# A routed expert layer on one core: the order of the first pairs, the grouping, and the final sum

### What is the reference?

```python
# x: [2, 512, 256]; 64 experts of width 176, top 6; shared experts of width 352
def layernorm(x): return (x - mean(x)) / sqrt(var(x) + 1e-5)

def attn(x):                       # W_act, W_val, W_rec
    ct = concat([shifted(x), x], -1)
    z = sigmoid(relu(ct @ W_act.T)).reshape(B, T, C // 2, 2)
    re, im = z / cummax(abs(z), axis=1)
    kv = complex_cumulative_product(re, im)
    r = sigmoid(relu(ct @ W_rec.T))
    return kv @ W_val.T * r ** 4

def ffn(x):                        # gate_w, experts_w1, experts_w2, shared_gate_up, shared_down
    probs = softmax(x @ gate_w.T)
    topk_w, topk_idx = top_k(probs, 6)
    topk_w = topk_w / sum(topk_w)
    combine = sum(one_hot(topk_idx, 64) * topk_w)
    y = silu(x @ experts_w1[e].T) @ experts_w2[e].T          # for every expert e
    g, u = split(x @ shared_gate_up.T)
    return sum_e(y * combine) + (silu(g) * u) @ shared_down.T

x = x + layernorm(attn(layernorm(x)))
x = x + layernorm(ffn(layernorm(x)))
```

### What was edited?

In the loop, pairs 2 to 4 are worked on alone with the turn of the next pair's rows behind their own first product, and their output behind that; before, the next pair's turn came first and the output of pair 2 and 3 came one pair later. Groups of two now run over pairs 5 to 26 (before 4 to 25); the first group turns the rows of the next one behind its products. A drain of TensorE signals only the first three pairs. VectorE's steps follow, and its computation of the weights begins with the first group. At the end, choice 2 is loaded whole once slots 62 and 63 have landed, and the four partial loads carry choices 0 and 1 alone. VectorE takes the statistics of the next pair of tiles before it refines the roots of the last, and x is added to tiles 0 to 5 by GpSimd instead of VectorE.

```diff
--- before.py
+++ after.py
@@ -260,13 +260,14 @@
         y_ps = sem("y_ps")
         y_done = sem("y_done")
         scat = [sem(f"scat{j}") for j in range(8)]
-        ya_in = {k: sem(f"ya_in{k}") for k in range(LOW, TOPK)}
+        ya_in = {k: sem(f"ya_in{k}") for k in range(2, TOPK)}
         yb_in = [sem(f"yb_in{p}") for p in range(4)]
         wk_done = sem("wk_done")
         diag_done = sem("diag_done")
         diag3_done = sem("diag3_done")
         high_done = sem("high_done")
         sum_ps = sem("sum_ps")
+        fin_pool = sem("fin_pool")
         fin_dve = sem("fin_dve")
         out_done = sem("out_done")
 
@@ -341,7 +342,7 @@
             at = T * n if n < 3 else (3 * T + width * (n - 3)) % (4 * T)
             return gsil[0:SC[n % 3][1], at:at + width]
 
-        QUADS = (4, 26)
+        QUADS = (5, 27)
         LATE = 4
         EXTRA_AT = 22
         in_loop = {13 + 14 * n // 5: 2 * RING + n for n in range(E // 2 - 2 * RING)}
@@ -499,13 +500,18 @@
 
             landed(complete(4) + 1, complete(3))
             sp.dma_start(ya[3], yr[:, 3]).then_inc(ya_in[3], 16)
-            landed(complete(3) + 1, NB - 1)
+            landed(complete(3) + 1, complete(2))
+            sp.dma_start(ya[2], yr[:, 2]).then_inc(ya_in[2], 16)
+            landed(complete(2) + 1, NB - 1)
             for p in range(4):
-                sp.dma_start(yb[:, :, 2 * p:2 * p + 2, :], yr[:, 0:LOW, 2 * p:2 * p + 2, :]).then_inc(yb_in[p], 16)
+                sp.dma_start(yb[:, 0:2, 2 * p:2 * p + 2, :], yr[:, 0:2, 2 * p:2 * p + 2, :]).then_inc(yb_in[p], 16)
 
             outv = out.rearrange("(c p) d -> p c d", p=P)
             for k in range(4):
-                sp.wait_ge(fin_dve, k + 1)
+                if k < 3:
+                    sp.wait_ge(fin_pool, 2 * k + 2)
+                else:
+                    sp.wait_ge(fin_dve, 1)
                 sp.dma_start(outv[:, 2 * k:2 * k + 2, :], work[:, 2 * k:2 * k + 2, :]).then_inc(out_done, 16)
             sp.wait_ge(out_done, 64)
 
@@ -586,6 +592,9 @@
                 pool.wait_ge(token_done, s // 2 + 1)
                 pool.indirect_dma_start(y_rows, bass.IndirectOffsetOnAxis(ap=token_i[:, s % 32:s % 32 + 1].bitcast(U32), axis=0),
                                         yS[:, s % 8, :], None).then_inc(scat[s % 8], 16)
+            for c in range(6):
+                pool.wait_ge(norm_act, 11 + c)
+                pool.tensor_tensor(work[:, c, :], work[:, c, :], x_sb[:, c, :], ALU.add).then_inc(fin_pool, 1)
 
 
         @block.scalar
@@ -1032,7 +1041,7 @@
 
             def alone(t):
 
-                return t < QUADS[0]
+                return t < 3
 
             def weights(s):
 
@@ -1063,12 +1072,10 @@
                         at = PK * k + 2 * P + r
                         mm = pe.matmul(h_b[t % 2][r:r + n, 2 * P:3 * P], w[:, at:at + n],
                                        xT[:, t % 4, i, k, :], start=(k == 0), stop=(k == KC - 1))
-                if not alone(t):
+                if alone(t):
+                    arrived(h_ps)
+                else:
                     mm.then_inc(h_ps, 1)
-                else:
-                    arrived(h_ps)
-                    if t > 1:
-                        arrived(tx_ps)
 
             def output(*ts):
 
@@ -1100,9 +1107,9 @@
                     for k in range(KC):
                         at = C * i + P * k
                         mm = pe.transpose(x_b[t % 2][:, at:at + P], src[:, P * k:P * k + P], ident[:])
-                if t < 3 and halves[-1] == 1:
+                if alone(t) and halves[-1] == 1:
                     arrived(tx_ps)
-                elif t > QUADS[0]:
+                elif not alone(t):
                     mm.then_inc(tx_ps, 1)
 
             pe.wait_ge(rank_read, 3)
@@ -1122,22 +1129,24 @@
             turn_rows(2)
             output(1)
             for t in range(2, QUADS[0]):
-                turn_rows(t + 1)
                 main(t)
                 rest(t)
-                if t > 2:
-                    output(t - 1)
+                turn_rows(t + 1)
+                output(t)
             turn_rows(QUADS[0] + 1)
-            output(QUADS[0] - 1)
             for a in range(*QUADS, 2):
-                turn_rows(a + 2)
-                turn_rows(a + 3)
+                if a > QUADS[0]:
+                    turn_rows(a + 2)
+                    turn_rows(a + 3)
                 main(a)
                 main(a + 1)
                 rest(a)
                 rest(a + 1)
                 if a > QUADS[0]:
                     output(a - 2, a - 1)
+                else:
+                    turn_rows(a + 2)
+                    turn_rows(a + 3)
             for t in range(QUADS[1], NP):
                 if t > QUADS[1] and t + 1 < NP:
                     turn_rows(t + 1)
@@ -1185,10 +1194,13 @@
             pe.wait_ge(ya_in[3], 16)
             for c in range(2, NT):
                 pe.matmul(in_sum(c), diag3(c), ya[3][:, c, :], start=False, stop=False)
+            pe.wait_ge(ya_in[2], 16)
+            for c in range(2, NT):
+                add_rows(2, c, ya[2][:, c, :])
             for p in range(1, 4):
                 pe.wait_ge(yb_in[p], 16)
                 for c in (2 * p, 2 * p + 1):
-                    for k in BY_PE:
+                    for k in BY_PE[1:]:
                         mm = add_rows(k, c, yb[:, k, c, :])
                 mm.then_inc(sum_ps, 1)
 
@@ -1608,17 +1620,12 @@
             take_output(1)
             for t in range(2, QUADS[0]):
                 take_rows(t + 1)
-                for n in range(2 * t - 8, 2 * t - 6):
-                    if n >= 0:
-                        weigh(n)
-                if t > 2:
-                    take_output(t - 1)
+                take_output(t)
             take_rows(QUADS[0] + 1)
-            take_output(QUADS[0] - 1)
             for a in range(*QUADS, 2):
                 take_rows(a + 2)
                 take_rows(a + 3)
-                for n in range(2 * a - 8, min(2 * a - 4, 4 + 3 * TOPK)):
+                for n in range(2 * (a - QUADS[0]), min(2 * (a - QUADS[0]) + 4, 4 + 3 * TOPK)):
                     weigh(n)
                 if a > QUADS[0]:
                     take_output(a - 2)
@@ -1664,12 +1671,6 @@
                 dve.tensor_copy(ya[5], work[:]).then_inc(o_y, 1)
                 dve.wait_ge(o_y, E * NT + 2)
 
-            def final_add(p):
-
-                cs = slice(2 * p, 2 * p + 2)
-                dve.wait_ge(norm_act, 12 + 2 * p)
-                dve.tensor_tensor(work[:, cs, :], work[:, cs, :], x_sb[:, cs, :], ALU.add).then_inc(fin_dve, 1)
-
             def add_choice(k, of):
 
                 settle()
@@ -1686,18 +1687,28 @@
                                               ALU.mult, ALU.add))
             dve.wait_ge(ya_in[3], 16)
             add_choice(3, lambda c: ya[3][:, c, :])
+            dve.wait_ge(ya_in[2], 16)
+            add_choice(2, lambda c: ya[2][:, c, :])
             dve.wait_ge(yb_in[0], 16)
-            for k in BY_PE:
+            for k in BY_PE[1:]:
                 add_choice(k, lambda c: yb[:, k, c, :])
             settle()
-            for p in range(4):
-                if p:
-                    dve.wait_ge(sum_ps, p)
+            def spread_of(p):
+
                 stats_of(in_sum if p else in_work, (2 * p, 2 * p + 1))
                 variances(2 * p, 2)
-                if p:
-                    final_add(p - 1)
-                sharpen(9 + p, 2 * p, 2, shifts=(p < 3))
+
+            spread_of(0)
+            sharpen(9, 0, 2)
+            dve.wait_ge(sum_ps, 1)
+            spread_of(1)
+            dve.wait_ge(sum_ps, 2)
+            spread_of(2)
+            sharpen(10, 2, 2)
+            dve.wait_ge(sum_ps, 3)
+            spread_of(3)
+            sharpen(11, 4, 2)
+            sharpen(12, 6, 2, shifts=False)
             for c in (6, 7):
                 mark(dve.tensor_scalar(work[:, c, :], in_sum(c), mv[:, c, 0:1], rstd[:, c:c + 1],
                                        ALU.subtract, ALU.mult))
```

### Where does the old version spend its time?

One profiled execution on the slowest core, in us unless ns is written; L12 is line 12 of the kernel. 1 busy time (PEld: TensorE's weight loads), 2 busy tenths in 40 slices (PEclk: granted clock), 3 DMA queues, 4 the chain that ended last, 5 costly groups with the idle time before them and its releaser, 6 DMA issues.

```text
span 259.7 us, 4379 instructions
## 1 busy us (share of the span) xinstructions
PE 229.5 (88%) x1427; PEld 176.6 (68%) x1427; DVE 177.2 (68%) x569; ACT 86.9 (33%) x216; POOL 120.5 (46%) x141
## 2 busy tenths in 40 slices
PE   5899999888489899995999999999999999989590
PEld 5784778643147666563688888788888787668470
DVE  3879999999999873584498888534544443653675
ACT  2599552359223324710011111133333221140031
POOL 8000000027757777777753666545555774650000
PEclk9999999889989999999999999999999999999898
DMA  6999999999943333546899999999879584495913
GB/s 202 378 373 369 371 347 386 421 416 416 419 156 119 116 119 131 187 163 202 239 306 405 288 286 401 361 335 396 326 256 352 202 265 149 175 333 188 377 40 121
DMA packets 34983, 72.00 MB, mean 277 GB/s; under 512 B 4560, under 2 KB 24592, under 8 KB 34576
## 3 DMA queue, kind: packets, MB, share of 16 engines
q1 hardware_dynamic: 29392, 55.68, 61.4%
q0 software_dynamic: 5568, 16.03, 16.3%
HBM read 44.89 MB, written 26.80 MB: 276 GB/s over the span
## 4 chain that ended last, share of the span: by engine, by line
PE 46%; POOL 16%; DMA 16%; issue 9%; DVE 8%; PEld 1%; SPq 1%; ACT 1%; PEldq 0%; POOLq 0%; ACTq 0%; DVEq 0%
POOL x_slots L551 15%; PE bank L1085 8%; PE bank L1054 8%; DMA early<-x_slots 6%; PE bank L1081 5%; PE bank L1064 5%; DMA x_slots<-rows,slot_i 4%; PE bank L1156 4%; PE bank L1102 3%; PE bank L841 3%; PE bank L824 3%; PE bank L832 3%; DMA w_all<-y_rows 2%; DMA y_rows<-zbuf,token_i 2%; PE bank L814 1%
## 5 line engine op out<-in xcount | busy, mean ns | idle before, releaser
L587 POOL DMA_INDIRECT y_rows<-zbuf,token_i x66 | 64.9, 983 | 43.1 <-DVE zbuf L1597 30.0
L551 POOL DMA_INDIRECT x_slots<-rows,slot_i x48 | 47.7, 993 | 66.8 <-DVE slot_i L1387 50.8
L1597 DVE COPY zbuf<-bank 128x256 f32<-128x256 f32 x66 | 24.9, 419 | 42.8 <-PE bank L1085 41.8
L740 ACT ACTIVATE sgu_sb<-bank 128x256 f32<-128x256 f32 x33 | 12.7, 385 | 93.0 <-PE bank L1064 79.8
L1085 PE MATMUL bank<-w_all,sgu_sb 128*128 128x256 f32 x128 | 33.4, 396 | 0.0
L1054 PE MATMUL bank<-work,w_all 128*128 128x128 f32 x256 | 32.2, 275 | 0.0
L1054 PEld LDWEIGHTS bank<-work,w_all 128*128 128x128 f32 x256 | 30.5, 192 | 0.9 <-issue 0.8
L874 PE MATMUL bank<-x2nT,sgu_sb 128*128 128x256 f32 (+3 forms) x72 | 24.8, 487 | 6.2 <-DVE nt L1528 3.6
L1085 PEld LDWEIGHTS bank<-w_all,sgu_sb 128*128 128x128 f32 x128 | 22.6, 189 | 9.2 <-issue 7.0
L1581 DVE COPY work<-bank 128x512 f32<-128x512 f32 x33 | 22.4, 683 | 6.9 <-PEq L770 6.3
L874 PEld LDWEIGHTS bank<-x2nT,sgu_sb 128*128 128x128 f32 (+1 forms) x72 | 12.8, 187 | 16.7 <-issue 12.5
(11 more groups left out here) (237 smaller groups left out, 365.2 us busy)
## 6 DMA issues: line engine op xcount, KB each, us to landing
w_all<-pairs SPq DMA_DIRECT2D x32, 752.0 KB, 10.7
x_slots<-hidT SPq DMA_DIRECT2D x8, 1152.0 KB, 12.6
early<-x_slots SPq DMA_DIRECT2D x64, 144.0 KB, 6.6
w_all<-y_rows SPq DMA_DIRECT2D x3, 1024.0 KB, 5.6
w_all<-y_rows SPq DMA_DIRECT2D x4, 768.0 KB, 6.9
y_rows<-zbuf,token_i POOLq DMA_INDIRECT x66, 5.5
x_sb<-x SPq DMA_DIRECT2D x4, 256.0 KB, 4.7
out<-work SPq DMA_DIRECT2D x4, 256.0 KB, 2.1
```

What stands on the lines that cost most here:

```text
L551: return pool.indirect_dma_start(x_slots, bass.IndirectOffsetOnAxis(ap=slot_i[:, c, k:k + 1], axis=0), rows[:, c, :], None)
L587: pool.indirect_dma_start(y_rows, bass.IndirectOffsetOnAxis(ap=token_i[:, s % 32:s % 32 + 1].bitcast(U32), axis=0), yS[:, s % 8, :], None) ...
L1597: dve.tensor_copy(yS[:, s % 8, :], y_b[s % 4][:, 0:C]).then_inc(y_done, 1)
```

### What were the times without the change?

| what | us |
|---|---|
| time, median of 3 runs | 259.42 (257.99 to 260.24) |
| profiled execution, own time | 261.69 |
| profiled execution, span | 259.7 |
| TensorE busy | 229.5 (88% of the span) |
| VectorE busy | 177.2 (68%) |
| GpSimd busy | 120.5 (46%) |
| ScalarE busy | 86.9 (33%) |
| mean granted clock of TensorE | 0.977 of full |
| loads of one whole choice (1,024 KB), issue to landing, median | 5.6 |
| loads of three choices for two tiles (768 KB), issue to landing, median | 6.9 |
| scatters to y_rows, issue to landing, median | 5.5 |
| loads of a slot's rows (144 KB), issue to landing, median | 6.6 |

### What was predicted before the run?

The prediction took the kernel's middle as bound by TensorE, with waits at the loop's start and the end. 0.8 + 2.7 - 0.3 - 0.3 = 2.9 us less than 259.4 gave 256.5 us, range 253.5 to 259.3.

### Did it help?

The edit cost 2.3% of the run time.

The changed kernel takes 265.81 us (median, 264.53 to 267.76), the kernel before 260.08 us (257.99 to 264.25) over the same number of runs. The ratio is 1.0231 with a 95% interval of 1.0186 to 1.0275: the change makes the kernel slower by 2.3%. The profiled execution took 265.11 us with a span of 263.3 us, against 261.69 and 259.7 before.

What follows compares the result with a forecast made beforehand.

Steps and rivals of the forecast that it cites:

- the order of the pairs: Start of the expert loop: pair 2's matmuls use TensorE's 2.43 us wait for pair 3's rows; net gain about 0.8 us.
- a shorter sum behind the last load: At the end, TensorE does 12 of 36 matmuls in idle time, finishing at 250.3 instead of 253.02; gain 2.7 us.
- VectorE's roots: Behind the last matmul VectorE loses one 0.69 us add, gains root 11's four small steps (about 0.8); loss about 0.3 us.
- GpSimd's adds: Its two last adds run beside VectorE's end; if slow, they delay the last store by up to 1 us, on average 0.3.
- The load of choice 2: At the end, it can start at 233.8, behind choice 3's load, and should be there near 240 us.
- The forecast stall: In the loop, turns 9 and 10 need loads whose tokens were read only four to six us before; stall 1 to 2 us.

### Why was the prediction wrong?

The forecast was 256.5 us, faster by 2.9 us: 0.8 from the order of the pairs, 2.7 from a shorter sum behind the last load, less 0.3 for VectorE's roots and 0.3 for GpSimd's adds. The kernel became slower by 2.3%, 265.8 us against 260.1.

**The main cause: GpSimd was given the last work but one, and an engine's work is over only when its closing drain is.** GpSimd's drain at the end of the program ended 8.0 us behind its last instruction. Before, that instruction was the last scatter, issued at 231.02 us; the drain was over at 240.6 us, hidden under the final sum, which went on for another 16.5 us. The change put six adds of x on GpSimd, the last of which ended at 255.02 us, so the drain ended at 263.0 us, while the last store had landed and SyncE was through at 259.3 us: 3.7 us at the very end with every engine idle. The forecast priced "GpSimd's adds run beside VectorE's end" at 0.3 us, by what the stores wait for. That step failed: it asked who waits for the adds, and not what GpSimd itself still had to do behind them. The proof is in four runs. A memset of a single column on GpSimd, 0.10 us long and waited for by nobody, added to the kernel before behind VectorE's last add, made SyncE wait 6.0 us at the end and the kernel slower by 1.8% (0.8 to 2.9). The same memset, placed 9.6 us ahead of the end of that add, left that wait at 0.2 us (0.7% slower, 0.2 to 1.3). The six adds alone, without any other part of the change, made it slower by 2.6% (1.8 to 3.5). With the adds back on VectorE and the rest of the change kept, the ratio fell from 1.0231 to 1.0056 (0.9996 to 1.0116). The two memsets show the mechanism in their traces, the other two runs that this part carries the loss.

**The term of 2.7 us for TensorE's sum came out in size by luck, and it was off the path.** The forecast had TensorE do 12 of its last 36 matmuls early, in time that was idle, and end its last matmul at 250.3 us; it ended at 249.75, 3.3 us earlier than before. Two things helped that the forecast did not have: the last scatter landed 3.07 us behind its issue instead of 5.58, so that the last loads were issued 2.1 us earlier than before, and the 36 matmuls took 8.06 us at a granted clock of 1.00, where the forecast took 0.27 us each from a stretch at 0.65 and 0.93 (9.74 us).

The step that failed is that the end moves with TensorE. Behind the last matmul VectorE had 4.1 us of work before; now it had 7.2 us, because it was the slower of the two: 2.5 us for a pair of tiles (statistics, add, root), against 1.8 us for eight matmuls. With choice 2 loaded whole as the only change, VectorE's last add ended 5.6 us behind the last matmul, and the measured time did not fall (1.0063, 1.0019 to 1.0108). The trace of the kernel before had this limit in it: VectorE waited 1.53 us for TensorE ahead of the second pair's statistics and 0.23 us ahead of the third's, 1.8 us in all. That was the room in that execution, and it was less than 2.7. It came with the low clock: in the kernel with only the pairs reordered, whose sum is the old one, the 36 matmuls took 8.04 us and VectorE waited for none of them, so there a faster sum had nothing to give.

**The load of choice 2 started on time and came late.** It was issued at 233.99 us (233.8 forecast) but there at 241.69, not near 240. The forecast allowed the load 6.2 us, and it took 7.7: in this execution the load of choice 3 had been issued only 1.4 us ahead of it (at 232.61 us, where it was 227.97 before) and the four partial loads followed from 234.59. For VectorE this mattered more: its first partial load, 8.3 us behind its issue, set the start of its last stretch at 242.92 us.

**The 0.3 us for the new order of statistics and roots was too small.** The forecast put this at one add less and four small steps more. But the statistics of tiles 6 and 7 were ready at 251.8 us, and their first root stands in ScalarE's program behind the scaling of tiles 4 and 5, which had to wait for VectorE's root of those tiles; VectorE then sat idle for 1.24 us ahead of the last root, and just as long with the adds given back to it. Before, 0.51 us lay between these steps, and an add of x filled it. GpSimd's adds also stretched VectorE's small steps beside them: the step that adds epsilon took 0.54 and 0.50 us instead of 0.17, products of two columns 0.58, 0.65 and 0.24 instead of 0.16. With the adds on VectorE all of these were 0.15 to 0.17 us again. Each of the five ended within 0.04 us of the end of a GpSimd add; so did all six that were stretched (0.40 to 0.50 us) in the kernel where only the adds had been moved. What such a step lost was the rest of the add beside it. From the timeline of the changed kernel:

```profile
251.07 1.40 POOL L597 TENSOR_TENSOR work<-work,x_sb 128x256 f32<-128x256 f32 x2 [1.87 <-ACT work L612]
251.32 0.50 DVE L1236 TENSOR_SCALAR ve<-mv 128x2 f32<-128x2 f32 x1
...
251.91 0.58 DVE L1243 TENSOR_TENSOR nt<-nt,ve 128x2 f32<-128x2 f32 x1
```

The two adds end at 251.79 and 252.47, the two steps at 251.82 and 252.49.

The Trainium skill's GPSIMD Engine Reference, Specifications, says that GpSimd's access to SBUF is shared with VectorE, with contention for VectorE instructions that read two SBUF inputs or use a two-port mode; the trace agrees for the products, which have two inputs. The step that adds epsilon has one; in which mode it ran no run here shows. The stretching cost about 1.7 us of VectorE's time, nearly as much as the adds it had been relieved of (three of 0.69 us), so from the first partial load to the last add VectorE took 14.1 us with GpSimd's help and 14.3 without.

**The order of the pairs.** The forecast was that pair 2's matmuls would fill TensorE's wait of 2.43 us for the rows of pair 3, less a stall of 1 to 2 us at turns 9 and 10, 0.8 us in all. The wait fell to 0.66 us. The forecast stall did not come: at turns 9 and 10 TensorE waited 0.35 us, and that for a copy of VectorE. A stall of 1.19 us for rows stood at turn 12 instead, at 145 us, and was absent in the trace with this part alone. The changed kernel's loop ended at 229.45 us, 0.4 us later than before, but it had turned pair 2's rows 1.5 us later (116.10 against 114.62 us): from there to the end of the last output it took 113.4 us instead of 114.4, and 112.6 with this part alone. The time with this part alone was the same (1.0006, 0.9955 to 1.0057). A gain of 0.8 us lies inside that interval; the traces speak for it, the times neither show nor refute it.

What stays open: the 0.56% that is left with the adds back on VectorE has an interval that reaches zero, and a kernel with an added early memset and no visible wait differed from the kernel before by 0.72% too. No cause for it is claimed. Nor is all of the loss traced: the 3.7 us of waiting for the drain are 1.4% of the time, while the whole change cost 2.3% (1.9 to 2.8) and the six adds alone 2.6% (1.8 to 3.5).

### What carries over to other kernels?

Before giving an engine its first work near the end of a program, look at what that engine does at the closing line, in the waits of SyncE's queue and in the drains there: here GpSimd's last instruction had to end 8 us ahead of the last store's landing to be free. Adds as short as 0.7 us are then dearer than on the busy engine they were taken from. And when the engine that seems to set the end is made faster, take as the gain only the idle time that the next engine has left in the same stretch: here 1.8 us of waits in one trace and none in another, not the 2.7 us taken from TensorE.

### What was not expected of the hardware?

The length of GpSimd's drain hardly depends on what came last. Measured from the end of the last instruction it ran 8.0 us behind a memset of 0.10 us (twice: 8.13 us in all) and behind an add of 0.72 us (twice: 8.995 and 8.993 us from its start, about 1 us ahead of that end), and 8.4 to 9.2 us behind a scatter (the four kernels with nothing on GpSimd behind its last scatter). The drains of TensorE, VectorE and ScalarE ended within 0.1 us of the end of their last work. Whether it is this long only in programs whose GpSimd has issued scatters was not tried.

In the two kernels that hold GpSimd's adds the scatters to y_rows take 0.969 to 0.970 us (median; the shortest 0.963) on GpSimd, though all of them run before the first add; in the six without them it is 0.960 (the shortest 0.954):

```profile
L593 POOL DMA_INDIRECT y_rows<-zbuf,token_i x66: 964/970/1414, 122.3 to 231.5; - x66
```

The scatters to x_slots show the same (0.969 and 0.970 against 0.960 and 0.961) and lie on the chain that ended last; there are 48 of them, which makes about 0.4 us. Why was not found.

A GpSimd add of 128x256 took 0.72 us, where VectorE did 128x512 in 0.69 us: half the speed. The Trainium skill's GPSIMD Engine Reference, Engine selection, gives about 2 times for operations with two inputs; the trace agrees.

TensorE's clock moved with the waits ahead of the sum. Before, TensorE was idle for 2.71 us, and in the 3.72 us behind that the granted clock was 0.65, in the next 6.00 us 0.93, between its two levels of 1.2 and 2.4 GHz; 36 matmuls took 9.74 us. In the kernel with only the pairs reordered the idle time was 1.45 us, the clock 1.00, and the same 36 matmuls took 8.04 us, 0.22 each. So about 1.7 us of the 9.74 goes with the clock. The stretches before (from to, length, busy of TensorE, weight loads, VectorE, ScalarE, GpSimd, granted clock, DMA share, GB/s):

```profile
243.28:247.00 3.72, 3.72 (x11) 3.08 (x12) 2.44 (x11) 0.91 (x3) 0.00 (x0) 0.65 0.89 332
247.00:253.00 6.00, 6.00 (x26) 4.86 (x24) 4.65 (x20) 1.81 (x5) 0.00 (x0) 0.93 0.13 44
```

and with only the pairs reordered:

```profile
242.23:246.00 3.77, 3.77 (x17) 3.34 (x18) 3.26 (x14) 0.94 (x3) 0.00 (x0) 1.00 0.87 329
246.00:250.30 4.30, 4.27 (x20) 3.42 (x18) 3.91 (x18) 1.78 (x5) 0.00 (x0) 1.00 0.18 61
```
